# The router front of the first routed sequence, made inside the FFN stage before it

### What does this kernel compute?

```python
x = x + 0.5 * L0_ffn(layernorm(x))     # 8 experts, top 2
x = x + L0_attn(layernorm(x))
x = x + 0.5 * L0_ffn(layernorm(x))     # second FFN stage (layer 2)
x = x + 0.5 * L1_ffn(layernorm(x))     # first routed stage (layer 3)
x = x + L1_attn(layernorm(x))          # scan
x = x + 0.5 * L1_ffn(layernorm(x))     # second routed stage (layer 5)

def L0_ffn(x):                         # 8 experts of 128 x 128
    w, sel = top_k(x @ gate_w.T, 2); w_full = scatter(softmax(w), sel)
    return einsum('ne,ned->nd', w_full, einsum('nc,edc->ned', x, expert_w))

def L1_ffn(h):                         # 16 experts, heads of 64
    logits = normalize(h) @ normalize(sim_matrix) - sigmoid(gates)
    rw = softmax of relu(logits) over the experts above zero, or over the top 2 where none is
    q, k, v = (einsum('bte,bted->btd', rw, einsum('btc,ecd->bted', h, proj)) for proj in (q_proj, k_proj, v_proj))
    attn = causal softmax attention of q, k, v
    return einsum('bted,edc->btc', attn[:, :, None, :] * rw[..., None], o_proj)
```

### What was edited?

The front of routed sequence 0 in layer 3 is taken out of the routed stage and laid on the clock of the second FFN stage from its unit 32 on (each engine's slots are counted from there). `by_clock` leaves out front 0 in layer 3. GpSimd makes the norm's two powers inside layer 2. TensorE waits for the FFN's last use of bank 1 first. The first 8 wide reads of layer 3 wait, instead of for nothing but the rows, for the FFN product that last read the same buffer. Layer 5 keeps its own front.

```diff
-def by_clock(front, front_at, back, back_at):
-    return [...] + [(front(b), UNIT * (b - 1), front_at) for b in range(NB)]
+def by_clock(front, first, front_at, back, back_at):
+    return [...] + [(front(b), UNIT * (b - 1), front_at) for b in range(first, NB)]
...
 # SyncE, widen(r, m)
                 if n >= SLOTS:
                     sp.wait_ge(xe_made, seen(expert_before(r, m)))
+                else:
+                    sp.wait_ge(xe_made, seen(2 * FFN - GSLOTS + n + 1))
...
 # GpSimd
             def norms(layer):
-                for b in range(NB):
+                for b in range(1 if layer == 3 else 0, NB):
...
                     if layer == 0:
                         rest_of_constants()
+                    else:
+                        rstd_of(3 * NB)
+                        invn_of(0)
...
 # ScalarE, in ffn; then in routed
-                steps = ffn_clock(front, (6, 7, 8, 9, 10, 11, 17, 21), *([(prep(), HALF, (4, 10))] if layer == 0 else []))
+                steps = ffn_clock(front, (6, 7, 8, 9, 10, 11, 17, 21), (prep(), HALF, (4, 10)) if layer == 0 else (routed(3, 0, early=True), HALF, (7, 17, 21, 25)))
-                steps = by_clock(front, (6, 14, 17, 19), back, ...)
+                steps = by_clock(front, 1 if layer == 3 else 0, (6, 14, 17, 19), back, ...)
...
 # TensorE: the front gets one more wait, then the same in ffn
                     pe.wait_ge(wT_sb, seen(n))
+                    if early:
+                        pe.wait_ge(gT_sb, seen(4))
                     xT(g, ps=1)
-                steps = ffn_clock(front, (7, 8, 9, 10, 11, 12, 20), *([(prep(), HALF, (5, 9))] if layer == 0 else []))
+                steps = ffn_clock(front, (7, 8, 9, 10, 11, 12, 20), (prep(), HALF, (5, 9)) if layer == 0 else (routed(3, 0, early=True), HALF, (6, 8, 20, 23)))
...
 # VectorE, in ffn
-                steps = ffn_clock(front, (0, 1, 2, 3, 4, 6, 13, 14, 15, 16, 19, 20), *([(prep(), HALF, (1, 2, 7, 13, 19))] if layer == 0 else []))
+                steps = ffn_clock(front, (0, 1, 2, 3, 4, 6, 13, 14, 15, 16, 19, 20), (prep(), HALF, (1, 2, 7, 13, 19)) if layer == 0 else (routed(3, 0, early=True), HALF, (0, 1, 4, 5, 12, 13, 14, 16, 18, 20)))
...
 # in routed, on ScalarE, TensorE and VectorE
-            def routed(layer, r):
+            def routed(layer, r, early=False):
...
+                if early:
+                    return front(0)
```

More of the change, by code:

```diff
@@ L98, in due @@
             next(steps)
-def by_clock(front, front_at, back, back_at):
-    return [(back(b), UNIT * b, back_at) for b in range(NB)] + [(front(b), UNIT * (b - 1), front_at) for b in range(NB)]
+def by_clock(front, first, front_at, back, back_at):
+    return [(back(b), UNIT * b, back_at) for b in range(NB)] + [(front(b), UNIT * (b - 1), front_at) for b in range(first, NB)]
 GROUP = 4
@@ L784, in qkv_copies @@
                             act.activation(v2[:, 2 * h:2 * h + 2, d, :], qkv[:, :, P:3 * HD], ACT.Copy).then_inc(qkv_sb, 1)
-                steps = by_clock(front, (6, 14, 17, 19), back, (18, 22, 23, 25, 26, 28, 29, 31, 32, 34))
+                steps = by_clock(front, 1 if layer == 3 else 0, (6, 14, 17, 19), back, (18, 22, 23, 25, 26, 28, 29, 31, 32, 34))
                 for u in CLOCK:
@@ L1102, in spread @@
                     pe.matmul(bank[2 + p % 2][:], pick2[:, k, :, :].rearrange("p a c -> p (a c)"), wT3[c % 3][:], start=True, stop=True).then_inc(bc_ps, 1)
-                steps = by_clock(front, (5, 7, 16, 18), back, (18, 20, 23, 26, 28, 29, 30, 31, 32, 33))
+                steps = by_clock(front, 1 if layer == 3 else 0, (5, 7, 16, 18), back, (18, 20, 23, 26, 28, 29, 30, 31, 32, 33))
                 for u in CLOCK:
@@ L1482, in back @@
                     yield
-                steps = by_clock(front, (0, 1, 3, 4, 10, 11, 12, 13, 15, 16), back, (22, 25, 28, 31, 37, 50))
+                steps = by_clock(front, 1 if layer == 3 else 0, (0, 1, 3, 4, 10, 11, 12, 13, 15, 16), back, (22, 25, 28, 31, 37, 50))
                 for u in CLOCK:
```

### What did one profiled run look like?

The page is one execution under the profiler, slowest core; times in us unless marked ns, Lnnn a source line. Parts: engine busy times, 40 slices in busy tenths (PEclk is TensorE's granted clock), DMA queues, the critical chain, the costliest instruction groups (busy, mean ns, idle before and its releaser), DMA issues.

```text
span 1651.7 us, 21271 instructions
## 1 busy us (share of the span) xinstructions
PE 1408.3 (85%) x7178; PEld 1019.0 (62%) x7178; DVE 1150.0 (70%) x2582; ACT 528.7 (32%) x1015; POOL 533.2 (32%) x446
## 2 busy tenths in 40 slices
PE   2887877595999999987888888978978599999997
PEld 2884544595899999962333323323323489999996
DVE  3785663485577777541998989889899557777753
ACT  2203444200122222214555545555454012222221
POOL 1150000001000000002899788788899100000000
PEclk9997998797999999987899999999989689999999
DMA  4650000562333332301332322222332333333330
GB/s 151 204 193 1 1 0 1 193 218 103 104 103 104 104 103 104 104 0 34 97 101 73 94 88 86 88 87 82 91 99 67 103 103 110 110 110 110 110 110 13
DMA packets 93162, 155.11 MB, mean 94 GB/s; under 512 B 11703, under 2 KB 21374, under 8 KB 92926
## 3 DMA queue, kind: packets, MB, share of 16 engines
q1 hardware_dynamic: 93054, 153.76, 28.6%
HBM read 150.31 MB, written 3.41 MB: 93 GB/s over the span
## 4 chain that ended last, share of the span: by engine, by line
PE 65%; DVE 15%; issue 11%; ACT 3%; POOL 3%; DMA 2%; DVEq 0%; POOLq 0%; SPq 0%; ACTq 0%
PE bank L1090 21%; PE bank L1093 7%; PE bank L1205 6%; PE bank L952 5%; DVE hs L1558 3%; PE bank L1144 3%; PE bank L983 3%; PE bank L1050 2%; DVE both L1550 2%; PE bank L1035 2%; DVE xe L1558 2%; PE bank L1102 2%; PE bank L1032 2%; PE bank L992 2%; PE bank L1042 1%
## 5 line engine op out<-in xcount | busy, mean ns | idle before, releaser
L1090 PE MATMUL bank<-wqkv_sb,xe 128*128 128x192 f32 x2048 | 370.3, 333 | 10.4 <-DVE xe L1501 10.0
L1090 PEld LDWEIGHTS bank<-wqkv_sb,xe 128*128 128x128 f32 x2048 | 340.0, 194 | 21.7 <-DVE xe L1501 15.2
L1205 PE MATMUL bank<-both,ident 128*128 128x512 f32 x512 | 261.3, 636 | 42.7 <-DVE both L1550 36.1
L569 POOL TENSOR_TENSOR rstd<-ve,half_neg 128x4 f32<-128x4 f32 x32 | 37.6, 1174 | 730.5 <-DVE ve L1259 730.5
L853 ACT ACTIVATE bank<-dt,A 128x512 f32<-128x512 f32 x256 | 175.3, 688 | 193.4 <-DVE hs L1558 110.0
L1205 PEld LDWEIGHTS bank<-both,ident 128*128 128x128 f32 x512 | 94.8, 199 | 182.1 <-DVE both L1550 89.7
L1558 DVE TENSOR_TENSOR_SCAN xe<-bank,both 128x512 f32<-128x512 f32 x128 | 152.7, 1210 | 41.1 <-ACT bank L853 41.1
L601 POOL TENSOR_TENSOR both<-du,prT 128x512 f32<-128x512 f32 x128 | 161.0, 1269 | 26.5 <-DVE xe L1558 15.5
L601 POOL TENSOR_TENSOR both<-du,prob 128x512 f32<-128x512 f32 x128 | 160.7, 1270 | 22.2 <-DVE hs L1558 17.8
L1558 DVE TENSOR_TENSOR_SCAN hs<-bank,both 128x512 f32<-128x512 f32 x128 | 154.3, 1212 | 9.7 <-ACT bank L853 9.7
L952 PE MATMUL bank<-exp_sb,xe 128*128 128x128 f32 x1024 | 128.7, 284 | 26.5 <-DVE xe L1384 25.9
(11 more groups left out here) (256 smaller groups left out, 1990.7 us busy)
## 6 DMA issues: line engine op xcount, KB each, us to landing
dt<-w_rows SPq DMA_DIRECT2D x128, 256.0 KB, 4.1
du<-w_rows SPq DMA_DIRECT2D x128, 256.0 KB, 4.9
prob<-bc_dram SPq DMA_DIRECT2D x64, 256.0 KB, 3.3
prT<-bc_dram SPq DMA_DIRECT2D x64, 256.0 KB, 3.3
dt<-g_dram SPq DMA_DIRECT2D x32, 256.0 KB, 6.1
du<-g_dram SPq DMA_DIRECT2D x32, 256.0 KB, 6.8
g<-g_dram SPq DMA_DIRECT2D x32, 256.0 KB, 7.2
u<-g_dram SPq DMA_DIRECT2D x32, 256.0 KB, 6.8
```

Source lines behind the costliest of these rows:

```text
L569: pool.tensor_tensor(rstd[:], ve[:], half_neg[:, 0:NT], ALU.pow).then_inc(ln_rstd, 1)
L1090: m = pe.matmul(bank[4 + j // 2][:, (j % 2) * 3 * HD:(j % 2 + 1) * 3 * HD], x_e, wqkv_sb[:, e, :], start=(e == 0 and j % 2 == 0), stop=(e ...
L1205: pe.matmul(bank[4 + k % NH][:], ident[:], hc[k % HRING], start=False, stop=(SUM_RANK[k] == sums_of(k // UNITS, k % NH))).then_inc(hc_used, 1)
```

### How fast was the old version?

| | before |
|---|---|
| measured time, median of 3 | 1646.88 us (1643.15 to 1647.2) |
| profiled execution | 1653.55 us, span 1651.7 us |
| granted TensorE clock, mean | 0.929 |
| busy: TensorE / VectorE / ScalarE / GpSimd | 1408.3 (85%) / 1150.0 (70%) / 528.7 (32%) / 533.2 (32%) us |
| the chain that ended last | PE 65%, DVE 15%, issue 11%, ACT 3%, POOL 3%, DMA 2% |

### Did it help?

The edit saved 1.2% of the run time.

| | before | after |
|---|---|---|
| measured time, median | 1647.04 us (1643.15 to 1649.85, 4 runs) | 1627.62 us (1626.3 to 1629.25, 4 runs) |
| ratio after / before | | 0.9879, 95% interval 0.9859 to 0.99 |
| profiled execution | 1653.55 us, span 1651.7 us | 1626.3 us, span 1624.5 us |
| granted TensorE clock, mean | 0.929 | 0.941 |
| busy: TensorE / VectorE | 1408.3 / 1150.0 us | 1394.4 / 1147.2 us |

A forecast was written before the change was run, and what follows sets the result against it. The prediction took the chain to bound the kernel, with TensorE idle at the border for the router front and VectorE lengthening the FFN stage: 1646.9 - 20.8 + 6 - 2 = 1630 us, range 1624 to 1637.

The forecast's parts named there:

- The border was said to lose 20.8 us: Between second FFN and first routed stage: about 1.6 us stays before TensorE's first routed matmul, taking 20.8 us off the chain.
- The FFN stage was said to pay 6 us: FFN stage's second half: taking in the front lengthens it by 4.6 us for VectorE plus 1.5 for TensorE, 6 us.
- TensorE term: FFN stage's second half: TensorE's own share of the front, partly hidden in waits for VectorE, adds another 1.5 us.
- The VectorE term: FFN stage's second half: VectorE needs 24.8 us against TensorE's 17.6, less 2.6 of lead, so some 4.6 us longer.
- The clock was said to give back 2 us: Start of the routed stage: with a gap of 1.6 us the granted clock should stay up, worth 2 us.
- The way to the other side, stalls by strict order,: FFN stage: front steps in strict order stall VectorE and TensorE and delay wide reads, about 1653 us; slower given 0.015.

### Why was the prediction right?

The main cause: in the kernel before, TensorE stood idle for the router front of the routed stage's first sequence, and making that front and the first reads inside the FFN stage took the time from the last FFN residual to the first routed matmul from 22.57 us to 1.79. When that time was filled again with idle work (21.93 us), and all else left as in the changed kernel, the kernel took 1652.38 us beside 1651.13 for the kernel before, and the gain was gone.

Point by point:

- **The border was said to lose 20.8 us.** It lost 20.78. This could be read from the timeline before, since nothing but the front, one store of rows and one read stood in the gap, each waiting for the one before it, and what had to remain was one residual and one product. The read is the smaller part: with only the first reads put back behind the FFN stage the border was 4.76 us, 2.97 more, and the kernel took 1632.91 us. Some of the 20.78 us is clock too: with TensorE kept busy by idle matmuls in the border of the kernel before, the border was 1.6 us shorter (20.97 us), as the front's own matmuls took 3.01 us instead of 4.7.
- **The FFN stage was said to pay 6 us.** It paid 5.04: from its unit 26 to its last residual it took 40.77 us instead of 35.73; two more kernels with the same FFN stage paid 5.06 and 5.49. The size was nearly right and the split was wrong. The prediction gave VectorE 4.6 us and added 1.5 us for TensorE's own matmuls of the front. With VectorE's share alone added to the kernel before, the stretch took 5.27 us longer; with TensorE's share alone, 2.05; both together cost 5.04 to 5.49. So the step that failed is the addition of a TensorE term, which was worth nothing that these profiles can tell (within 0.3 us) instead of 1.5: VectorE sets the pace in those units, and TensorE does its share while it waits. The VectorE term was 0.7 us too small (4.6 for 5.27).
- **The clock was said to give back 2 us.** It gave 1.8. Before, the granted clock was 0.63 in the first 6 us of the routed stage, and TensorE got 24 matmul records done; after, 1.00 and 35. That the clock is the cause, and not the reads or VectorE, is shown by a kernel with the front left at the border and TensorE kept busy there with idle matmuls: 1.00 and 34 records, and the first sequence's q, k and v done after 23.14 us instead of 24.89, as in the changed kernel (23.09). In the changed kernel the rest of the stage took 0.76 us longer than before (314.84 us for 314.08), which no run explains; the same stretch lies between 312.67 and 314.86 us over all seven profiles. In the profile of before the clock was at 0.50, that is 1.2 of 2.4 GHz, from 383.4 us until the first routed matmul at 401.7 and some 4 us beyond it; before it fell, TensorE had been idle since 379.1. The Trainium skill, in "TensorE: Matmul & The Clock Gate" under "What's actually happening", says that the throttled state is the default and that activity releases it; the trace agrees, with 0.50 in the nearly idle border and 1.00 from 407 us on, once TensorE had worked again.
- **The way to the other side, stalls by strict order,** did not come. TensorE's waits for VectorE in the FFN stage were 1.7 us in four pieces after, the longest 0.7, and VectorE waited for nothing there but TensorE's units: each step of the front lies in a slot one or more units behind the step of the other engine that it needs. The FFN's own reads were not delayed: VectorE waited for them for 0.9 us in this stretch before and not at all after. The first routed reads did not disturb it either: the stretch was as long with them late (40.79 us) as with them early (40.77).
- **The sum.** The prediction had 1646.9 - 20.8 + 6 - 2 = 1630 us; the kernel took 1627.62. With the measured terms, 20.78 - 5.04 + 1.80 = 17.5 us, against 19.4 us between the medians and 16.5 to 23.2 by the interval. The change's own terms lie inside that, and come to 0.7 us more than the 16.8 us forecast. The other 1.9 us of the measured gain are not accounted for.

What stays open: the profiled executions differ by 27.2 us in span (1651.7 and 1624.5), 7.8 us more than the medians. The profile of before was itself a long execution, 6.5 us above that kernel's median, while the profile of after lay 1.3 us below its own. What the terms above leave of it, 9.7 us, lies in stages whose work the change does not touch: attention, with the first front of the FFN stage behind it, took 3.16 us less and the scan 7.05 us less (546.99 and 539.94 us). Attention also moved without the change, by 2.2 us between the kernel before and the one with idle matmuls in the border. The scan took 546.8 to 547.0 us in the four profiles with the front at the border, 539.9 and 540.3 us in the two with the border emptied or nearly so, and 543.98 us with the front early and the border padded, this last one on another chip. In the profiles of 540 us fewer stretches of the scan have a clock below 1.00: in 960 to 1020 us after it is 1.00, in the same part of the scan before it is 0.94. Whether the change has a hand in this, or the chip, or chance, is not shown; the timed runs leave 1.9 us for it, between -1.0 and 5.7 by the interval.

The Trainium skill says in "Perfetto Trace Analysis" under "Optimization Strategy" that kernels can have stretches with different busiest engines, and that interleaving them may help. Here a stretch in which TensorE was full and VectorE busy 28.14 of 35.73 us took in one in which TensorE was nearly idle (busy 4.70 of 20 us), and the trace agrees with what the skill says: 20.78 us gone for 5.04.

### What carries over to other kernels?

A border between two stages at which the busiest engine waits for a chain of small steps is worth what stands in the timeline between its last and its next instruction, less what the stage that takes the chain in must stretch. Size that stretch by the engine that is nearly full there together with the one that already is: take the demand of each over the units concerned, less the lead that the buffers give, and use the larger, not the sum (here 5.27 and 2.05 us alone, 5.04 to 5.49 together; this is one case). An idle border can cost some more behind it: here TensorE came back at a granted clock of 0.50 and lost 1.8 us. To see it, count the matmul records of the first microseconds.

### What did the runs show of the hardware?

- The list of waits undercounts what a starved TensorE loses. With VectorE's work of the front alone added to the kernel before, the FFN stage's second half was 5.27 us longer and the list held 3.1 us; the same 320 records stood as 37.78 us busy instead of 35.70.
- After TensorE had idled 4.79 us (first reads put back behind the FFN stage) the granted clock was 0.74 in the next 6 us, with 27 records; after 1.82 us (the changed kernel) it was 1.00, with 35. After 21.96 us of idling (28 idle products on VectorE in the border) it was 0.74 again, no lower than after 4.79.
- The scan's length moved by 7 us between profiles of kernels that run it alike, more than any cost of the change measured here. Four profiles agree on it to 0.2 us, two lie 7 us lower, and one lies between; agreement of single profiles of different kernels is no measure of its noise.
